# Quantised attention: one head in sixteen of the weights' transposes moved from DMA to TensorE

## The chip, the cores and the metric

The kernel runs on one core of a Trainium2 chip. The metric is the device time of one execution in microseconds (us). A core has five engines that run their own instruction streams and meet through semaphores: TensorE (PE, matmuls and transposes, writes to PSUM), VectorE (DVE), ScalarE (ACT), GpSimd (POOL) and SyncE (SP), which here only issues DMAs.

## What is computed

Two layers, each an attention and a mixture of experts. The change is in the attention of layer 1, which quantises its operands: the four batches of 256 tokens are one sequence in it, so that 1024 queries attend to 1024 keys, with 16 heads of 16 features:

```python
q = _fq_sym(q, axis=-1)            # integers -127..127 times a scale
k = _fq_sym(k, axis=-1)
v = _fq_sym(v, axis=2)
attn = jnp.einsum('bhqd,bhkd->bhqk', q, k)
attn = jax.nn.softmax(attn.astype(jnp.float32), axis=-1)
attn = _fq_unsigned(attn, axis=-1) # round(p / (max/255)) * (max/255)
out = jnp.einsum('bhqk,bhkd->bhqd', attn, v)
...
return out @ Wp + bp
```

Since every row of weights is rounded to 255 levels of its own maximum, the kernel computes exp(score - row maximum) * 255 straight into 16-bit integers 0 to 255.

## The kernel before

The tokens stand as NT = 8 tiles of P = 128; there are H = 16 heads, so `attend` walks over N = 128 steps, i = 16 t + h (query tile t, head h). One step of one head is a chain over all engines:

- `scores(i)` on TensorE (L2200): two matmuls of 512 columns give the scores of 128 queries against all 1024 keys, in one of three PSUM buffers `ps_s` of two banks each. It waits until the exp of step i - 3 has read its buffer (`exp_done`, i - 2), and for the query operand that GpSimd places (`q_ready`).
- VectorE takes the negated row maximum of the 1024 scores (`tensor_reduce`, L2264).
- GpSimd scales it to the exp's shift (L2171), and places the query operand of the same head of the next tile (`place_q`, L2150).
- ScalarE computes the exp with rounding to int16 and the row's sum (L2289), into one of six SBUF buffers `e`.
- SyncE issues one DMA transpose per step (L2161): 128 queries x 1024 keys, 16 bits each, become eight blocks of 128 keys x 128 queries in one of eight buffers `pT` (which lie in the tensors `vf` and `kf`; the trace uses these names). It waits for the exp, and for the transpose of four steps earlier to have landed (`n_turn` = 4 semaphores `turned`).
- `weigh(i)` on TensorE (L2220), eight matmuls that weigh the values with `pT`, accumulates all heads of a tile in `ps_o`. It is issued LAG_V = 6 steps after the scores of its step: at step i TensorE issues `scores(i)`, then `weigh(i - 6)`.

Semaphores are waited for in the order of the instruction streams, so a TensorE that waits for a transpose in `weigh` holds the scores behind it.

Beside this, once a tile: VectorE inverts the row sums of the tile before, after its reduction of head 2 (`invert`), TensorE turns them at head 3 (`turn_inv`, L2208, into `ps_inv`), ScalarE takes them out of PSUM (`take_inv`, L2280), and after its reduction of head 6 VectorE multiplies the finished tile of `ps_o` with them (`finish`, L2250); `weigh` of the next tile's head 0 waits for it. GpSimd makes a remainder of that product at head 10 (L2181) and adds a bias at head 12 (L2184).

The whole of `attend` is one block; the following stage starts on all engines once it is done.

Of the kernel before, what the change touches and what calls it, by code (L numbers as in the profile page):

```python
# [21 lines left out]
BF16 = mybir.dt.bfloat16  # L22
I16 = mybir.dt.int16
F16 = mybir.dt.float16
I32 = mybir.dt.int32
# [3 lines left out]
P = 128  # L29
B, S, D = 4, 256, 256  # L30
T = B * S
NT = T // P
NC = D // P
H, HD = 16, 16
HALF = 512
# [1184 lines left out]
class ExpertMemory:  # L1220
# [13 lines left out]
    def counted(self, c, name, last):  # L1234

        if name not in self.sems:
            self.sems[name], self.counts[name] = c.sem("moe_" + name), 0
        self.counts[name] += last
        return Counted(self.sems[name], self.counts[name] - last)


class Experts:
# [7 lines left out]
    def __init__(self, c, ctx, name, memory, order, spans, n_shared, first_slot, tails, n_m, n_a,  # L1250
# [12 lines left out]
        self.at = {step: i for i, step in enumerate(self.steps)}  # L1263
        self.N = len(self.steps)
        self.tails = tails(self.N)
        self.nth = [sum(p >= n_shared for p, h in self.steps[:i]) for i in range(self.N)]
        sb = lambda n, shape, dtype=F32: c.sb(f"{name}_{n}", shape, dtype, ctx=ctx)
# [13 lines left out]
        self.w_hi, self.w_lo = counted("w_hi", n_chunks), counted("w_lo", n_chunks)  # L1281
        self.gate_done, self.up_done = counted("gate_done", self.N), counted("up_done", self.N)
        self.silu_done, self.m_done = counted("silu_done", self.N), counted("m_done", self.N)
        self.routed_done = counted("routed_done", n_routed)
        self.a_hi, self.a_lo = counted("a_hi", self.N), counted("a_lo", self.N)
        self.down_done = counted("down_done", self.N)
# [811 lines left out]
def attend(c, a):  # L2098

    nc = c.nc  # L2100
    LAG_INV, LAG_V = 3, 6
    N = NT * H
    with ExitStack() as ctx:
        n_e, n_p, n_turn = 6, 8, 4
        e = [c.sb(f"qa_e{k}", [P, T], I16, ctx=ctx) for k in range(n_e)]

        pT = [x.bitcast(F16)[:, k * T:(k + 1) * T] for x in (c.vf[:].rearrange("p c t -> p (c t)"),
                                                             c.kf[:].rearrange("p t d -> p (t d)"))
              for k in range(4)]
# [8 lines left out]
        side = c.sb("qa_side", [P, 2], ctx=ctx)  # L2118
        dummy = c.sb("qa_dummy", [P, 1], ctx=ctx)
        ps_s = [c.ps(f"qa_s{k}", [P, T], ctx=ctx) for k in range(3)]  # L2120
        ps_inv = c.ps("qa_ps_inv", [P, NC, P], ctx=ctx)
        ps_o = c.ps("qa_o", [P, NC, P], ctx=ctx)
        unit_ready = c.sem("qa_unit_ready")
        side_ready = c.sem("qa_side_ready")
# [4 lines left out]
        shift_done = c.sem("qa_shift_done")  # L2129
        exp_done = c.sem("qa_exp_done")  # L2130
        turned = [c.sem(f"qa_turned{k}") for k in range(n_turn)]
        pv_done = c.sem("qa_pv_done")
        inv_done = c.sem("qa_inv_done")
        inv_turned = c.sem("qa_inv_turned")
        inv_taken = c.sem("qa_inv_taken")
# [4 lines left out]
        def tokens(t):  # L2140
            return slice(t * P, (t + 1) * P)

        def taken(engine, i):

            engine.wait_ge(turned[i % n_turn], i // n_turn * 16 + 16)

        def place_q(engine, t, heads, pairs, r):
            return engine.tensor_scalar(a.q_now[t % 2][:, heads, :], a.q_parts[:, pairs, tokens(t)], side[:, r:r + 1],  # L2150
                                        None, ALU.mult)

        with nc.Block() as block:

            @block.sync
            def _(sp):
                for i in range(N):
                    sp.wait_ge(exp_done, i + 1)
                    if i >= n_turn:
                        taken(sp, i - n_turn)  # L2160
                    sp.dma_start_transpose(pT[i % n_p].rearrange("p (n q) -> p n q", n=NT),  # L2161
                                           e[i % n_e][:].bitcast(F16)).then_inc(turned[i % n_turn], 16)

            @block.gpsimd
            def _(pool):
# [23 lines left out]
            @block.tensor  # L2189
            def _(pe):  # L2190
                def scores(i):
                    t, h = divmod(i, H)
                    if t == 0:
                        pe.wait_ge(q_first, 1)
                    else:
                        pe.wait_ge(q_ready, (t - 1) * H + h + 1)
                    if i >= 3:
                        pe.wait_ge(exp_done, i - 2)
                    for half in range(2):
                        ins = nc.tensor.matmul(ps_s[i % 3][:, half * HALF:(half + 1) * HALF], a.q_now[t % 2][:, h, :],  # L2200
                                               a.k_parts[:, h // 2, half * HALF:(half + 1) * HALF],
                                               start=True, stop=True)
                    ins.then_inc(s_done, 1)

                def turn_inv(t):
                    pe.wait_ge(inv_done, t + 1)
                    for ch in range(NC):
                        ins = nc.tensor.transpose(ps_inv[:, ch, :],  # L2208
                                                  inv[:, 8 * ch:8 * ch + 8, :].rearrange("p h d -> p (h d)"),
                                                  c.ident[:])  # L2210
                    ins.then_inc(inv_turned, 1)

                def weigh(i):
                    t, h = divmod(i, H)
                    ch, j = divmod(h, H // NC)
                    taken(pe, i)
                    if h == 0 and t > 0:
                        pe.wait_ge(o_taken, t)
                    for n in range(NT):
                        ins = nc.tensor.matmul(ps_o[:, ch, :], a.v_wide[n][:, ch, j * P:(j + 1) * P],  # L2220
                                               pT[i % n_p][:, n * P:(n + 1) * P], start=(j == 0 and n == 0),
                                               stop=(j == H // NC - 1 and n == NT - 1))
                    if h == H - 1:
                        ins.then_inc(pv_done, 1)

                for i in range(N + LAG_V):
                    t, h = divmod(i, H)
                    if i < N:
                        scores(i)
                    if i >= LAG_V and (h != LAG_V or t == 0):  # L2230
                        if h == LAG_V + 1 and t > 0:
                            weigh(i - LAG_V - 1)
                        weigh(i - LAG_V)
                    if h == LAG_INV and t > 0:
                        turn_inv(t - 1)

            @block.vector
            def _(dve):
                def invert(t):
                    dve.wait_ge(exp_done, (t + 1) * H)  # L2240
                    c.steps.on(dve).after(nc.vector.reciprocal(inv_one[:], total[:, t, :]))
                    nc.vector.tensor_copy(inv[:], inv_one[:].unsqueeze(2).to_broadcast([P, H, HD])
                                          ).then_inc(inv_done, 1)

                def finish(t):
                    dve.wait_ge(pv_done, t + 1)
                    dve.wait_ge(inv_taken, t + 1)
                    if t > 0:
                        dve.wait_ge(a_lo, t)
                    nc.vector.tensor_tensor(prod[:], ps_o[:], inv_t[:], ALU.mult).then_inc(o_taken, 1)  # L2250
                    dve.wait_ge(o_taken, t + 1)
                    nc.vector.tensor_copy(a.aT[0][:, :, tokens(t)], prod[:]).then_inc(a_hi, 1)

                for r in range(2):
                    for half in range(2):
                        nc.vector.memset(side[half * SLOT:(half + 1) * SLOT, r:r + 1],
                                         float(half == r)).then_inc(side_ready, 1)
                dve.wait_ge(side_ready, 4)
                place_q(nc.vector, 0, slice(0, H, 2), slice(0, NPAIR), 0)
                place_q(nc.vector, 0, slice(1, H, 2), slice(0, NPAIR), 1).then_inc(q_first, 1)  # L2260
                for i in range(N):
                    t, h = divmod(i, H)
                    dve.wait_ge(s_done, i + 1)
                    nc.vector.tensor_reduce(top[:, i % 4:i % 4 + 1], ps_s[i % 3][:], AX.X, ALU.max,  # L2264
                                            negate=True).then_inc(top_done, 1)
                    if h == 2 and t > 0:
                        invert(t - 1)
                    if h == LAG_V and t > 0:
                        finish(t - 1)
                invert(NT - 1)  # L2270
                finish(NT - 1)

# [306 lines left out]
```

## Time and profile before

| | |
|---|---|
| Time, median of 3 runs | 1206.83 us (1206.43 to 1207.28) |
| The profiled execution | 1201.99 us, span 1200.2 us, mean granted clock 0.958 |
| Busy, share of the span | PE 87%, DVE 64%, ACT 51%, POOL 29% |
| `attend`, first exp to last exp, start to start | 767.0 to 945.6 us |
| The exps (L2289) | 128 of 1202 ns, 153.0 us busy |
| The row maxima (L2264) | 128 of 1220 ns, 152.3 us busy |
| DMA transposes | 128, 2.8 us from issue to landing |
| DMA share, mean over the whole span | 29.6% of 16 engines |

Times are microseconds from the start of the span. In a group of a line's instructions, "busy" is their sum and "mean ns" that of one; the idle time after it is that of the engine just before these instructions, and the name behind the arrow is what ended it. The granted clock is TensorE's, as a share of its 2.4 GHz. Matmuls are pipelined: their durations overlap, and what one costs TensorE is the distance between starts.

### The profile page before, as it was taken

To read this page: it belongs to the slowest core of one execution; us is meant where nothing else is said; L and a number is where in the kernel's file an instruction comes from. 1 tells how busy PE (TensorE), PEld (TensorE's weight loads), DVE (VectorE), ACT (ScalarE), POOL (GpSimd) and SP (SyncE) were. 2 spreads that over 40 slices of the span, in tenths; PEclk is the share of its full clock that TensorE was granted. 3 is DMA by queue.
4 is the path that set the end of the run, shared out by engine and by line. 5 is a ranking of instruction groups with operands and counts; after the bars stand their busy time and mean duration, and the time that the engine had idled before them with its cause. 6 is when DMAs were issued, how large, how long until landed. Compare 5 with 4: busy or idle time off the path is not lost. (4 is left out here: it accounts for less than half of the span.)

```text
span 1200.2 us, 17337 instructions
## 1 busy us (share of the span) xinstructions
PE 1041.0 (87%) x5988; PEld 822.3 (69%) x5988; DVE 773.9 (64%) x1322; ACT 606.4 (51%) x1214; POOL 347.9 (29%) x501
## 2 busy tenths in 40 slices
PE   3999459999999998789999997687777696999997
PEld 1787338888888887567777775354444465888886
DVE  4699955665666665655665457789888575544454
ACT  4222046555655554733345444589898653333332
POOL 0122124222433232232312211276675242021200
PEclk9999769999999999989999999799999898999999
DMA  4000010011100100332333210389999723433321
GB/s 125 14 10 1 1 64 2 35 36 35 35 0 35 35 9 1 100 110 76 94 112 102 93 62 1 68 179 184 194 185 183 161 79 108 125 102 114 105 62 57
DMA packets 163107, 92.83 MB, mean 77 GB/s; under 512 B 140000, under 2 KB 141664, under 8 KB 162784
## 3 DMA queue, kind: packets, MB, share of 16 engines
q1 hardware_dynamic: 163040, 91.97, 29.6%
q8 instruction: 38, 0.62, 0.2%
q14 instruction: 29, 0.24, 0.1%
HBM read 57.07 MB, written 1.31 MB: 49 GB/s over the span
## 5 line engine op out<-in xcount | busy, mean ns | idle before, releaser
L2264 DVE TENSOR_REDUCE qa_top<-qa_s 128x1 f32<-128x1024 f32 x128 | 152.3, 1220 | 21.2 <-PE qa_s L2200 20.5
L2289 ACT ACTIVATE qa_e<-qa_s,qa_shift,kv_sq 128x1024 int16<-128x1024 f32 x128 | 153.0, 1202 | 22.2 <-POOL qa_shift L2171 21.1
L1333 POOL TENSOR_TENSOR moe_slot<-moe_raw,moe_slot 128x768 fp32r<-128x768 f32 x41 | 76.2, 1860 | 246.9 <-ACT moe_slot L1322 246.9
L2200 PE MATMUL qa_s<-kv_k_parts,hid 128*128 128x512 bf16 x256 | 79.1, 393 | 29.9 <-ACT qa_e L2289 23.4
L856 PE MATMUL ca_proj<-fT,ca_w 128*128 128x512 f32 x384 | 99.6, 407 | 3.2 <-DVE ca_w L966 3.2
L1363 PE MATMUL rb_moe_acc<-rb_moe_a,moe_slot 128*128 128x512 f32 x300 | 80.3, 405 | 11.5 <-DVE rb_moe_a L1409 11.3
L770 POOL TENSOR_TENSOR ca_e<-ca_e,ca_inv 128x128 f32<-128x128 f32 x64 | 25.6, 400 | 204.4 <-DVE ca_inv L1021 204.3
L1382 DVE TENSOR_TENSOR tb_moe_m<-tb_moe_ps_u,tb_moe_gated 128x512 f32<-128x512 f32 x48 | 33.2, 692 | 79.5 <-PE tb_moe_ps_u L1344 69.1
L856 PEld LDWEIGHTS ca_proj<-fT,ca_w 128*128 128x128 f32 x384 | 70.7, 192 | 18.2 <-DVE ca_w L966 3.6
L1382 DVE TENSOR_TENSOR rb_moe_m<-rb_moe_ps_u,rb_moe_gated 128x512 f32<-128x512 f32 x50 | 34.6, 691 | 72.3 <-PE rb_moe_ps_u L1344 44.7
L1344 PE MATMUL rb_moe_ps_g<-fT,moe_slot 128*128 128x512 f32 x300 | 80.7, 405 | 0.0
L1403 ACT ACTIVATE rb_moe_a<-rb_moe_m 128x512 fp32r<-128x512 f32 x50 | 31.5, 631 | 93.5 <-DVE rb_moe_m L1393 82.6
L1344 PE MATMUL rb_moe_ps_u<-fT,moe_slot 128*128 128x512 f32 x300 | 78.2, 396 | 0.0
L1363 PEld LDWEIGHTS rb_moe_acc<-rb_moe_a,moe_slot 128*128 128x128 f32 x300 | 56.6, 192 | 28.5 <-DVE rb_moe_a L1409 16.3
L1403 ACT ACTIVATE tb_moe_a<-tb_moe_m 128x512 fp32r<-128x512 f32 x48 | 30.1, 632 | 90.4 <-PE tb_moe_acc L1363 74.2
L2150 POOL TENSOR_SCALAR hid<-kv_q_parts,qa_side 128x128 bf16<-128x128 bf16 x112 | 67.9, 606 | 10.1
L1344 PEld LDWEIGHTS rb_moe_ps_u<-fT,moe_slot 128*128 128x128 f32 x300 | 56.3, 188 | 13.9 <-DVE rb_moe_m L1382 0.4
L1344 PEld LDWEIGHTS rb_moe_ps_g<-fT,moe_slot 128*128 128x128 f32 x300 | 56.5, 193 | 12.2
L902 PEld LDWEIGHTS ca_o<-ca_pT,ca_v 128*128 128x128 f32 x384 | 51.7, 189 | 13.3 <-DVE ca_oT L1005 6.3
L902 PE MATMUL ca_o<-ca_pT,ca_v 128*128 128x256 f32 (+1 forms) x384 | 53.8, 276 | 7.8 <-DVE ca_oT L1005 7.7
L881 PE MATMUL ca_s<-ca_k,ca_q 128*128 128x128 f32 (+1 forms) x384 | 59.1, 292 | 0.0
L1344 PE MATMUL tb_moe_ps_g<-fT,moe_slot 128*128 128x512 f32 x192 | 51.6, 404 | 8.4 <-POOL moe_slot L1333 8.4
(359 smaller groups left out, 2384.4 us busy)
## 6 DMA issues: line engine op xcount, KB each, us to landing
moe_raw<-in_rb_moe_w SPq DMA_DIRECT2D x25, 384.0 KB, 3.7
moe_raw<-in_tb_moe_w SPq DMA_DIRECT2D x24, 384.0 KB, 3.3
ca_raw<-in_ca_w SPq DMA_DIRECT2D x8, 768.0 KB, 4.2
tb_moe_rows<-tb_moe_routes SPq DMA_DIRECT2D x32, 192.0 KB, 2.8
rb_moe_rows<-rb_moe_routes SPq DMA_DIRECT2D x40, 128.0 KB, 2.9
tb_moe_rows<-tb_moe_routes SPq DMA_DIRECT2D x32, 128.0 KB, 2.9
ca_raw_o<-in_ca_wo SPq DMA_DIRECT2D x8, 256.0 KB, 2.6
tb_moe_rows<-tb_moe_routes SPq DMA_DIRECT2D x32, 64.0 KB, 2.7
```

Of the source, the lines that this page charges most:

```text
L856: ins = nc.tensor.matmul(b[:], w[x][:, m, ch, h * DH:(h + 1) * DH], c.fT[y][:, ch, half * HALF:(half + 1) * HALF], start=(n + ch == 0), st ...
L881: ins = nc.tensor.matmul(ps_s[k][:, c0:c0 + n_keys], qh[x][:, h, q0:q0 + P], kh[y][:, h, b * S:b * S + n_keys], start=False, stop=(tile == ...
L902: ins = nc.tensor.matmul(ps_o[:, h, q0:q0 + n_q], v[x][:, 2 * b + tile, h * DH:(h + 1) * DH], pT[k][y][:, c0:c0 + n_q], start=(tile == 0 a ...
L1333: self.c.nc.gpsimd.tensor_tensor(self.w(p, 1), self.memory.raw[p % 2][:], f32(self.w(p, 0)), ALU.subtract).then_inc(self.w_lo.sem, 1)
L1344: ins = nc.tensor.matmul(out, self.w(p, x)[:, c0:c0 + P], c.fT[y][:, ch, cols_of(h)], start=(n + ch == 0), stop=(n == 2 and ch == NC - 1))
L1363: ins = nc.tensor.matmul(self.acc[h][ch][:], self.w(p, x)[:, c0:c0 + P], self.a[j % self.n_a][y][:], start=(p == 0 and n == 0), stop=False ...
L1382: self.c.nc.vector.tensor_tensor(self.m[i % self.n_m][:], self.ps_u[:], self.gated[i % 2][:], ALU.mult).then_inc(self.m_done.sem, 1)
L1403: self.c.nc.scalar.activation(self.a[j % self.n_a][0][:], self.m[j % self.n_m][:], ACT.Copy).then_inc(self.a_hi.sem, 1)
L2150: return engine.tensor_scalar(a.q_now[t % 2][:, heads, :], a.q_parts[:, pairs, tokens(t)], side[:, r:r + 1], None, ALU.mult)
L2200: ins = nc.tensor.matmul(ps_s[i % 3][:, half * HALF:(half + 1) * HALF], a.q_now[t % 2][:, h, :], a.k_parts[:, h // 2, half * HALF:(half + ...
L2264: nc.vector.tensor_reduce(top[:, i % 4:i % 4 + 1], ps_s[i % 3][:], AX.X, ALU.max, negate=True).then_inc(top_done, 1)
L2289: nc.scalar.activation(e[i % n_e][:], ps_s[i % 3][:], ACT.Exp, bias=shift[:, i % 4:i % 4 + 1], scale=a.sq[:, t, h:h + 1], accum_out=total[ ...
```

## The change

Head 9 of each tile (`ON_PE` = 9; eight of the 128 steps) is no longer turned by a DMA. Its eight 128x128 blocks are turned by TensorE, into a PSUM bank of their own (`ps_turn`, which the turned inverses now share), and VectorE copies them to the same place `pT` as 512 32-bit words a row. TensorE does so at step h = 11, after `scores` and `weigh` of that step; VectorE copies at step h = 12, after its reduction. SyncE walks over the remaining 120 steps, with its four semaphores counted by the place in that list. Whoever waited for a transpose of head 9 now waits for `copied`. `turn_inv` waits for `copied` too, since it writes to the same bank, and `turn` for `inv_taken`.

```diff
+    ON_PE, LAG_T = 9, 2
+    by_dma = [i for i in range(N) if i % H != ON_PE]
...
-        ps_inv = c.ps("qa_ps_inv", [P, NC, P], ctx=ctx)
+        ps_turn = c.ps("qa_ps_turn", [P, HALF], ctx=ctx)
+        ps_inv = ps_turn[:, 0:NC * P].rearrange("p (c q) -> p c q", c=NC)
...
+        on_pe, copied = c.sem("qa_on_pe"), c.sem("qa_copied")
...
         def taken(engine, i):
-            engine.wait_ge(turned[i % n_turn], i // n_turn * 16 + 16)
+            if i % H == ON_PE:
+                engine.wait_ge(copied, i // H + 1)
+            else:
+                place = by_dma.index(i)
+                engine.wait_ge(turned[place % n_turn], place // n_turn * 16 + 16)
...
-                for i in range(N):
+                for place, i in enumerate(by_dma):
                     sp.wait_ge(exp_done, i + 1)
-                    if i >= n_turn:
-                        taken(sp, i - n_turn)
+                    if place >= n_turn:
+                        taken(sp, by_dma[place - n_turn])
                     sp.dma_start_transpose(pT[i % n_p].rearrange("p (n q) -> p n q", n=NT),
-                                           e[i % n_e][:].bitcast(F16)).then_inc(turned[i % n_turn], 16)
+                                           e[i % n_e][:].bitcast(F16)).then_inc(turned[place % n_turn], 16)
...
+                def turn(i):
+                    pe.wait_ge(exp_done, i + 1)
+                    if i >= H:
+                        pe.wait_ge(inv_taken, i // H)
+                    for n in range(NT):
+                        ins = nc.tensor.transpose(ps_turn[:].bitcast(BF16)[:, n * P:(n + 1) * P],
+                                                  e[i % n_e][:, n * P:(n + 1) * P].bitcast(BF16), c.ident_bf[:])
+                    ins.then_inc(on_pe, 1)
+
                 def turn_inv(t):
                     pe.wait_ge(inv_done, t + 1)
+                    pe.wait_ge(copied, t + 1)
...
                     if h == LAG_INV and t > 0:
                         turn_inv(t - 1)
+                    if i < N and h == ON_PE + LAG_T:
+                        turn(i - LAG_T)
...
+                def take_turned(i):
+                    dve.wait_ge(on_pe, i // H + 1)
+                    nc.vector.tensor_copy(pT[i % n_p].bitcast(I32), ps_turn[:].bitcast(I32)).then_inc(copied, 1)
...
                     if h == LAG_V and t > 0:
                         finish(t - 1)
+                    if h == ON_PE + LAG_T + 1:
+                        take_turned(i - LAG_T - 1)
```

## Rows read from the trace of the kernel before

**Rows 1.** Waits, 764 to 954 us: who waited for whom, us, times, longest.
```profile
ACT qa_e L2289 <- POOL qa_shift L2171: 21.1, 33, 3.5
```

**Rows 2.** Windows: length, busy PE, PEld, DVE, ACT, POOL; PEclk, DMA share, GB/s.
```profile
879.58:901.80 22.22, 16.80 (x162) 10.14 (x162) 20.02 (x21) 20.26 (x35) 15.32 (x34) 1.00 0.96 190
```

**Rows 3.** Line 2161, the transposes: ns min/median/max of an issue; landing.
```profile
L2161 SPq DMA_TRANSPOSE vf<-qa_e x64: 1231/1263/2437, 768.3 to 943.5; - x64
...
DMA to landing us min/median/max: 2.7/2.8/5.2
```

**Rows 4.** Timeline of SyncE's queue: start, us, what, how many; three stretches.
```profile
785.44 5.33 SPq L2161 DMA_TRANSPOSE kf<-qa_e  x4
...
836.23 6.26 SPq L2161 DMA_TRANSPOSE vf<-qa_e  x4
...
944.89 5.32 SPq L2161 DMA_TRANSPOSE kf<-qa_e  x4
```

**Rows 5.** Timeline of ScalarE: exps of heads 9 and 10, 9 to 11, 10 and 11.
```profile
823.41 1.19 ACT L2289 ACTIVATE qa_e<-qa_s,qa_shift,kv_sq 128x1024 int16<-128x1024 f32 x1
...
825.43 1.20 ACT L2289 ACTIVATE qa_e<-qa_s,qa_shift,kv_sq 128x1024 int16<-128x1024 f32 x1 [0.73 <-POOL qa_shift L2171]
...
914.77 1.19 ACT L2289 ACTIVATE qa_e<-qa_s,qa_shift,kv_sq 128x1024 int16<-128x1024 f32 x1
...
915.95 1.20 ACT L2289 ACTIVATE qa_e<-qa_s,qa_shift,kv_sq 128x1024 int16<-128x1024 f32 x1
...
917.63 1.20 ACT L2289 ACTIVATE qa_e<-qa_s,qa_shift,kv_sq 128x1024 int16<-128x1024 f32 x1 [0.39 <-POOL qa_shift L2171]
...
938.80 1.20 ACT L2289 ACTIVATE qa_e<-qa_s,qa_shift,kv_sq 128x1024 int16<-128x1024 f32 x1
...
940.73 1.20 ACT L2289 ACTIVATE qa_e<-qa_s,qa_shift,kv_sq 128x1024 int16<-128x1024 f32 x1 [0.63 <-POOL qa_shift L2171]
```

**Rows 6.** Timeline of TensorE at 822.7: idle time before it and its releaser.
```profile
822.72 0.62 PE L2220 MATMUL qa_o<-vf,moe_v 128*128 128x128 f16 x8 [1.28 <-DMA vf<-qa_e]
```

**Rows 7.** Timeline, end of the stage: last exp, last group of `weigh`.
```profile
945.61 1.19 ACT L2289 ACTIVATE qa_e<-qa_s,qa_shift,kv_sq 128x1024 int16<-128x1024 f32 x1
...
951.76 0.62 PE L2220 MATMUL qa_o<-kf,moe_v 128*128 128x128 f16 x8 [0.72 <-DMA kf<-qa_e]
```

**Rows 8.** Timeline of TensorE before the stage; line 1856, VectorE's copies from PSUM.
```profile
741.54 0.61 PE L1839 MATMUL rb_moe_ps_u<-ident_bf,kv_rows 128*128 128x128 bf16 x8
741.98 0.61 PE L1839 MATMUL rb_moe_acc<-ident_bf,kv_rows 128*128 128x128 bf16 x8
...
L1856 DVE COPY kv_q_parts<-rb_moe_ps_g x2: 684/688/692, 745.7 to 760.7; 128x1024 bf16<-128x1024 bf16 x2
```

**Rows 9.** Timeline of tile 6, heads 11 to 13, all engines.
```profile
915.64 3.60 DVE L2264 TENSOR_REDUCE qa_top<-qa_s 128x1 f32<-128x1024 f32 x3
...
916.20 0.59 PE L2200 MATMUL qa_s<-kv_k_parts,hid 128*128 128x512 bf16 x2
...
919.30 0.73 POOL L2184 TENSOR_TENSOR x_res<-x_res,kv_bias_p 128x256 f32<-128x256 f32 x1
...
920.11 0.27 POOL L2171 TENSOR_SCALAR qa_shift<-qa_top,kv_sq 128x1 f32<-128x1 f32 x1
```

**Rows 10.** A window at the lower clock; TensorE; exps of heads 7 and 8, tiles 1, 6.
```profile
796.26:799.67 3.41, 3.41 (x27) 2.86 (x28) 1.97 (x3) 2.49 (x4) 1.50 (x3) 0.50 1.01 192
...
796.24 1.87 PE L2220 MATMUL qa_o<-vf,moe_v 128*128 128x128 f16 x16 [0.55 <-DVE qa_prod L2250]
...
797.95 1.20 ACT L2289 ACTIVATE qa_e<-qa_s,qa_shift,kv_sq 128x1024 int16<-128x1024 f32 x1 [0.50 <-POOL qa_shift L2171]
...
800.62 1.20 ACT L2289 ACTIVATE qa_e<-qa_s,qa_shift,kv_sq 128x1024 int16<-128x1024 f32 x1 [1.37 <-POOL qa_shift L2171]
...
912.14 1.20 ACT L2289 ACTIVATE qa_e<-qa_s,qa_shift,kv_sq 128x1024 int16<-128x1024 f32 x1 [0.50 <-POOL qa_shift L2171]
...
913.57 1.20 ACT L2289 ACTIVATE qa_e<-qa_s,qa_shift,kv_sq 128x1024 int16<-128x1024 f32 x1
```

## The prediction

> **What bounds the kernel now.** I read the stage's waits first, then the tiles' windows, then the queue of transposes, then single heads. Only `attend` is touched: 128 heads (eight tiles of 16), 767.0 to 952.4 us of the trace, and everything after it starts when it ends. In the waits of the stage ScalarE idles for 21.1 us, nominally for GpSimd's small shift [rows 1], which itself only follows the scores. A tile takes about 22.2 us [rows 2], in which ScalarE is busy for 20.26, VectorE for 20.02 and the DMA engines for a 0.96 share: no single engine is far ahead, so the question is which one ends last.
>
> The queue of transposes answers it. One issue takes 1.26 us and lands 2.8 us after it starts [rows 3]. Back to back, four take 5.33 us, that is (5.33 - 1.26) / 3 = 1.355 us each, and now and then a group takes longer, 6.26 us [rows 4]. A head of exps costs ScalarE only 1.18 to 1.20 us where nothing holds it [rows 5]. So the queue falls behind and TensorE, which issues in order, meets a transpose that has not landed: at 822.72 `weigh` begins after 1.28 us of waiting for the DMA, right in front of a pair of score matmuls [rows 6]. The exp that this holds starts 825.43 - 823.41 = 2.02 us after its predecessor; the same two heads in an undisturbed tile are 915.95 - 914.77 = 1.18 apart, so this stall is worth 0.84 us [rows 5]. I compared every head's interval with that of the same head in undisturbed tiles and found seven such stalls: 0.84, 0.64, 1.26, 0.65, 0.79, 1.35 and, the last, (940.73 - 938.80) - (917.63 - 915.95) = 0.25 us [rows 5]: 5.8 us together. At the end the queue is behind too: the last exp ends at 945.61 + 1.19 = 946.80, the last transpose is issued at 944.89 + 5.32 - 1.26 = 948.95 [rows 4, 7], 2.15 us later, where a queue that keeps up needs 0.1 to 0.3. The last `weigh` begins at 951.76 [rows 7], as that transpose lands. Without the seven stalls a tile would take 22.2 - 0.65 = 21.6 us; the queue needs 16 x 1.355 = 21.7 plus its slow groups. The two are close, and that limits what the change can give.
>
> **What it removes.** Eight of 128 transposes leave the queue: 8 x 1.355 = 10.8 us of queue time, the most that can be won. It is not what will be won, since the exps don't run that fast. Per tile the queue then needs 15 x 1.355 = 20.3 us, plus a slow group (about 0.9 us, 6.26 against 5.33 [rows 4]), 21.3 together, against 21.6 for the engines. So it keeps up, and a slow group delays one landing by 1 to 2 us, which the lag of six heads between exp and `weigh` should take. I take 5.8 - 0.6 = 5.2 us from the stalls (0.6 left for slow groups that meet a head with little room; ends 3.5 and 5.8) and 1.8 us at the end (ends 1.0 and 2.0): 7.0 us.
>
> **What it adds on TensorE.** `turn`: eight 128x128 bf16 transposes a tile at head 11, after `weigh` and ahead of the scores of head 12. The same operation on the same sizes stands in the trace just ahead of the stage: eight in 0.61 us, the next eight 0.44 us after them [rows 8]. Price 0.44 us a tile. Its wait for the exp of head 9 is the one that the scores of head 12 have anyway, `copied` and `inv_taken` are met long before, and behind it are queued only those scores.
>
> Weighed against it, the Trainium skill, page "VectorE: DVE Perf Modes", section "The three transpose paths", gives 390 ns for one 128x128 transpose on TensorE and 1309 ns by DMA. By that figure eight would cost 3.1 us instead of 0.44, and the sum would turn to slower; rows 8 speak against it for transposes in a row. It is rival 4.
>
> **What it adds on VectorE.** One copy a tile of 128x512 int32 from PSUM, after the reduction of head 12 and ahead of that of head 13. Not in the trace in this form; the nearest is the copy of as many bytes from PSUM, 128x1024 bf16, 0.69 us [rows 8]. I take 0.69 (ends 0.55 and 0.8).
>
> **What of this lies on the path.** The loop over heads (scores, reduction, shift, exp, and scores again three heads on) has almost no room: VectorE and ScalarE both give one head in 1.2 us. Where work is added, then, is everything. Head 13 has cover now. VectorE's reductions of heads 11 to 13 run from 915.64 for 3.60 us and are done at 919.24, but the shift of head 13 comes only at 920.11, because GpSimd first adds the bias, 919.30 + 0.73 = 920.03 [rows 9]. After the change: scores of head 12 at 916.20 + 0.44 = 916.64, their end and the reduction 0.6 us later (the pair takes 0.59), 917.25 to 918.45; copy until 919.2; reduction of head 13 until 920.4; shift at 920.5 instead of 920.11. Of 0.44 + 0.69 = 1.13 us added, 0.4 stays, and I carry 0.35 as head 14 gives a little back. That is for tiles 1 to 7; in tile 0 GpSimd has less to do and the loop starts tighter: between 0.35 and 1.13, taken at 0.7. Cost 0.7 + 7 x 0.35 = 3.15 us (ends 0 and 8 x 1.13 = 9.0). If the cover is gone, 9.0 is the price.
>
> **TensorE's clock.** In the middle of the stage the granted clock fell from 1.00 to 0.50 (2.4 to 1.2 GHz) twice, the first time from 796.26, as TensorE came out of a wait for VectorE's `finish`; such a stretch makes an exp 800.62 - 797.95 = 2.67 us late against 913.57 - 912.14 = 1.43 undisturbed: 1.24 us each [rows 10]. The change doesn't touch that wait, so I leave two; one more or one less is 1.24 us.
>
> **Sum.** 7.0 - 3.15 = 3.85 us less. The profiled execution took 1201.99 us (span 1200.2) and would take 1198.1. The median of the runs is 1206.83, 4.8 us above the profiled one; the difference is taken over: 1206.83 - 3.85 = 1203.0 us. Its own range, with one clock stretch more or less and the ends above, is 1200.5 to 1205.5.
>
> **The rivals.**
> 1. All added work is hidden behind GpSimd and behind waits: cost 0, gain 7.0, 1199.8 us. For it: head 11 in tiles 1 to 7 also waits for GpSimd. Against it: the 0.4 us worked out from rows 9.
> 2. The cover isn't there: all 9.0 us are paid against 7.0 won, 1208.8 us, no change that can be told. For it: a loop with so little room passes every delay on. Against it: the bias add in rows 9. It includes the case that the skipped slot brings the queue nothing.
> 3. Slower, by the clock: around the turn TensorE falls to 1.2 GHz in each tile. Price as in rows 10, 1.24 us, eight times: 1203.0 + 9.9 = 1212.9. It decides from (3.85 + 2.4) / 1.24, five extra stretches, on. Against it: the turn adds work to TensorE where it had some, and takes waits away. The Trainium skill, page "TensorE: Matmul & The Clock Gate", section "Part 4: PE-mode transpose", says that a transpose does not count as activity for the clock; this is the rival that it would bring.
> 4. The transposes don't stream: each waits for the one before. One alone lasts 0.61 - 7/8 x 0.44 = 0.22 us by rows 8, eight of them 1.8 us in place of 0.44; 1.3 us more in each of eight tiles, 10.6 us, gives 1213.6. It decides from 0.8 us more in a tile on; against it stand rows 8 themselves.
>
> **How the numbers follow.** Forecast 0.56, rival 1 0.15, rival 2 0.19, rival 3 0.06, rival 4 0.04. About 0.2% (2.4 us) is what a measurement can tell. Of the forecast three quarters lie below 1204.4, the rest within; rival 1 is faster; rival 2 is within in four of five; rivals 3 and 4 are slower. Faster 0.42 + 0.15 = 0.57, same 0.14 + 0.16 = 0.30, slower 0.13. The range takes in rival 1 and most of rival 2: 1199.0 to 1208.5.
>
> **What would show it.** 120 transposes instead of 128; the last one issued within 0.5 us of the last exp's end; next to no exp late behind a landing; eight VectorE copies of about 0.69 us; the first to the last exp 178.6 us now, 176 to 177 after; the shift of head 13 about 0.4 us later within its tile. Wrong it would be if the copy took over 1 us, if the queue were still behind at the end, if its slow groups came more often, or if TensorE's clock fell in more or fewer stretches.

## The result and the profile after

The changed kernel took 1196.95 us (median of 5 runs, 1195.88 to 1199.80) against 1206.43 us of the kernel before (5 runs, 1203.83 to 1207.28): ratio 0.993, 95% interval 0.9913 to 0.9947, 8.4 us less by the ratio, 9.5 by the medians. Forecast were 3.85 us less and, at the low end, 1199.0. The direction was right and the size too small by more than half.

The profiled execution of after took 1198.74 us, its span 1197.0. The page's groups for the stage:

```profile
L2317 ACT ACTIVATE qa_e<-qa_s,qa_shift,kv_sq 128x1024 int16<-128x1024 f32 x128 | 153.1, 1203 | 17.6 <-POOL qa_shift L2181 16.4
L2290 DVE TENSOR_REDUCE qa_top<-qa_s 128x1 f32<-128x1024 f32 x128 | 151.6, 1218 | 13.4 <-PE qa_s L2210 13.0
```

ScalarE's idle time for the shift fell from 21.1 [rows 1] to 16.4 us. The line views of `qa_e`, one of the kernel before, one of after (first and last start stand behind the durations), give the length of the stage:

```profile
L2289 ACT ACTIVATE qa_e<-qa_s,qa_shift,kv_sq x128: 1192/1203/1227, 767.0 to 945.6; 128x1024 int16<-128x1024 f32 x128
```

```profile
L2317 ACT ACTIVATE qa_e<-qa_s,qa_shift,kv_sq x128: 1193/1204/1222, 771.0 to 945.4; 128x1024 int16<-128x1024 f32 x128
L2171 SPq DMA_TRANSPOSE kf<-qa_e x64: 1231/1260/2755, 777.9 to 947.5; - x64
L2171 SPq DMA_TRANSPOSE vf<-qa_e x56: 1231/1262/2458, 772.4 to 941.1; - x56
L2220 PE MATMUL qa_ps_turn<-ident_bf,qa_e x64: 219/219/230, 784.9 to 939.0; 128*128 128x128 bf16 x64
```

120 transposes are left and 64 blocks go over TensorE. The way from the first to the last exp was 945.6 - 767.0 = 178.6 us and is 174.4 now. But the stage begins 4.0 us later in the trace of after, though nothing ahead of it was changed: 2.5 us of that arise between 462 and 485 us and 0.9 by 520 us, where layer 0's attention ends and its experts begin, and where TensorE's clock fell in other stretches; the part behind the stage was 2.0 us shorter, in the same way. So one profile of each does not tell the size of the change, and the windows are read tile by tile below. Those of after, from the first exp of a tile to that of the next (columns as in rows 2):

```profile
793.00:814.66 21.66, 17.22 (x170) 10.78 (x170) 20.37 (x22) 20.21 (x34) 15.41 (x34) 1.00 0.93 186
814.66:836.33 21.67, 17.16 (x170) 10.90 (x170) 20.38 (x22) 20.22 (x35) 15.41 (x34) 1.00 0.92 173
836.33:858.16 21.83, 16.81 (x170) 10.80 (x170) 20.28 (x22) 20.21 (x34) 15.47 (x35) 1.00 0.96 187
858.16:880.43 22.27, 17.45 (x172) 10.64 (x170) 20.50 (x22) 20.38 (x37) 15.35 (x34) 1.00 0.98 182
880.43:902.09 21.66, 16.89 (x168) 10.68 (x169) 20.37 (x22) 20.20 (x34) 15.41 (x34) 1.00 0.95 172
902.09:925.06 22.97, 18.72 (x176) 12.21 (x173) 20.49 (x22) 20.23 (x34) 15.41 (x34) 0.93 0.96 183
```

Against 22.22 of rows 2, an undisturbed tile is 21.66 us with 0.35 us more of VectorE in it. Two tiles without a stretch at the lower clock are longer, 21.83 and 22.27 us; in the second of them a landing still holds exps, as TensorE's timeline shows:

```profile
870.74 0.62 PE L2240 MATMUL qa_o<-kf,moe_v 128*128 128x128 f16 x8 [0.86 <-DMA kf<-qa_e]
```

The last tile shown has a stretch at the lower clock (0.93 in the mean) and is 1.31 us longer.

### The profile page after: what moved, and what is told of

Its sections match the earlier page's. It is cut to its first block and busy times, and to the rows that moved or that the text cites. A ratio compares the mean times of both kernels' runs of the same rounds, so it can differ in the third digit from the quotient of the medians.

```text
span 1197.0 us, 17472 instructions
## 1 busy us (share of the span) xinstructions
PE 1044.5 (87%) x6052; PEld 828.4 (69%) x6052; DVE 777.4 (65%) x1330; ACT 607.2 (51%) x1214; POOL 348.9 (29%) x501
## 3 DMA queue, kind: packets, MB, share of 16 engines
HBM read 57.07 MB, written 1.31 MB: 49 GB/s over the span
## 5 line engine op out<-in xcount | busy, mean ns | idle before, releaser
L2317 ACT ACTIVATE qa_e<-qa_s,qa_shift,kv_sq 128x1024 int16<-128x1024 f32 x128 | 153.1, 1203 | 17.6 <-POOL qa_shift L2181 16.4
L443 PE MATMUL ha_psS<-ha_qk_prod,ident_sb 128*128 128x256 f32 x256 | 59.0, 391 | 0.0
```

The costliest lines, as they stand in the source:

```text
L2317: nc.scalar.activation(e[i % n_e][:], ps_s[i % 3][:], ACT.Exp, bias=shift[:, i % 4:i % 4 + 1], scale=a.sq[:, t, h:h + 1], accum_out=total[ ...
```

## The experiments

In all runs below, "chain" is the way from the first to the last exp in that run's profile. Times are medians, ratios are against the kernel before on the same chip, with the 95% interval. The theory at the start, A: the gain is made inside the stage; the added work is dearer on paper than on the chip, and part of the gain is TensorE's clock.

**The changed kernel again** (no edit).

> The changed kernel once more, for a second profile and for the spread. Theory A (the gain is made inside the stage: fewer exps held by a landing, and an added cost of 0.1 to 0.2 us a tile instead of the 0.35 forecast): first to last exp 173 to 175.5 us as in the first profile (174.4), time 1195 to 1200. Theory B (the gain beyond 5.5 us is TensorE's clock elsewhere, in stretches that fall differently from execution to execution): the distances outside the stage differ between the two profiles of this same kernel by 1 to 4 us.

Measured: 1196.7 us against 1204.5, ratio 0.994 (0.9917 to 0.9964). Its profile:

```profile
L2317 ACT ACTIVATE qa_e<-qa_s,qa_shift,kv_sq x128: 1192/1203/1222, 767.8 to 939.8; 128x1024 int16<-128x1024 f32 x128
...
767.82:789.59 21.77, 16.46 (x132) 9.56 (x134) 19.43 (x18) 19.74 (x32) 14.56 (x33) 0.80 0.76 156
...
811.24:832.89 21.65, 16.80 (x167) 10.90 (x170) 20.36 (x22) 20.20 (x35) 15.32 (x34) 1.00 0.92 174
832.89:854.54 21.65, 16.71 (x167) 10.89 (x170) 20.36 (x22) 20.20 (x35) 15.32 (x34) 1.00 0.93 192
854.54:876.19 21.65, 16.83 (x167) 10.90 (x170) 20.36 (x22) 20.20 (x34) 15.33 (x34) 1.00 0.90 183
```

A chain of 172.0 us, a first tile of 21.77 and six of 21.64 to 21.67: no exp is held by a landing, and after the first tile the clock doesn't fall. It lies one microsecond below the range that I gave. Theory B holds beside it: the stage began at 767.8 here and at 771.0 in the first profile of the same kernel, and what follows the stage differs by 2.8 us.

**The price alone.** All 128 steps by DMA, and head 9 turned and copied as well, to a place that nobody reads.

```diff
-    by_dma = [i for i in range(N) if i % H != ON_PE]
+    by_dma = list(range(N))
...
-                    nc.vector.tensor_copy(pT[i % n_p].bitcast(I32), ps_turn[:].bitcast(I32)).then_inc(copied, 1)
+                    nc.vector.tensor_copy(scratch[:], ps_turn[:].bitcast(I32)).then_inc(copied, 1)
```

ScalarE also waits here for the turn of head 9 before it writes over its exps, since TensorE reads them too.

> All 128 DMA transposes stay, and head 9 is also turned on TensorE and copied by VectorE to a place nobody reads. Theory A: the queue still sets the pace, so most of the added work vanishes in its waits; first to last exp 178 to 181 us against 178.6 before, heads 11 to 14 of an undisturbed tile 0.1 to 0.2 us longer, time within 3 us of before. Rival (the loop over heads passes everything on, 0.35 us a tile or more, and only the first profile was lucky): 181 to 187 us, time 3 to 9 us longer than before.

Measured: 1206.25 us against 1204.5, ratio 1.0013 (1.0002 to 1.0023), chain 952.3 - 771.9 = 180.4 us, with two stretches at the lower clock. As A said: work that costs TensorE 0.44 and VectorE 0.6 us in each of eight tiles adds 1.6 us by the ratio, while the queue is full.

**The relief alone.** Head 9 is turned by nobody; its `weigh` takes what head 1 left in the buffer, so this head's part of the attention is not computed.

```diff
-                    if i < N and h == ON_PE + LAG_T:
-                        turn(i - LAG_T)
...
-                    if h == ON_PE + LAG_T + 1:
-                        take_turned(i - LAG_T - 1)
```

> Head 9 of each tile is neither turned by DMA nor by TensorE: its weigh reads what head 1 left, so the output of that head is not the reference's. This is the relief of the queue without its price. Theory A: stalls gone as in the changed kernel and nothing added: first to last exp 172.5 to 174 us, 0.5 to 1.5 us less than the changed kernel, time 1194 to 1199. Rival of the prediction (the added work costs 3 us): 171 to 172 us, 3 us less than the changed kernel.

Measured: 1198.6 us, ratio 0.9942 (0.9927 to 0.9957), chain 944.1 - 768.7 = 175.4 us. Neither theory had that: less work, and no faster than the changed kernel. Its windows say why (tiles 0, 2 and 3; the granted clock is the third number from the end):

```profile
768.69:790.13 21.44, 16.18 (x124) 9.18 (x126) 19.16 (x17) 19.69 (x32) 14.57 (x33) 0.79 0.78 154
...
812.97:834.43 21.46, 16.21 (x159) 10.56 (x162) 19.94 (x21) 20.15 (x34) 15.33 (x34) 1.00 0.89 185
834.43:857.27 22.84, 17.53 (x159) 11.70 (x162) 20.02 (x21) 20.26 (x34) 15.32 (x34) 0.93 0.95 170
```

A tile of this kernel is 21.46 us, 0.19 less than with turn and copy. That is the price of head 9 in a tile from the middle of the stage, measured; the first and the last tile are dearer (further down). But in every second tile TensorE fell to 1.2 GHz for 3.4 us, at 798.0, 842.4, 886.8 and 931.2, which costs 1.38 us each time.

**Another place.** Head 2 in place of head 9.

```diff
-    ON_PE, LAG_T = 9, 2
+    ON_PE, LAG_T = 2, 2
```

> As the changed kernel, but head 2 is turned instead of head 9: TensorE turns it at head 4, VectorE copies after the reduction of head 5, where GpSimd's bias add and remainder give no cover. If the cover by GpSimd is what keeps the price small: 0.5 to 1.1 us more in each tile, first to last exp 178 to 183 us, time 4 to 8 us longer than the changed kernel. If the price is small wherever the work stands: 174 to 176 us and the same time.

Measured: 1209.4 us against 1204.5, ratio 1.0039 (1.0023 to 1.0056), chain 181.8 us: slower than the kernel before, though only the place differs from the changed kernel. It is 12.7 us above the changed kernel's 1196.7, where I gave 4 to 8: besides the place itself the chain holds four stretches at the lower clock, hence a run further down that takes them out.

**The kernel before again** (no edit).

> The kernel before once more, for a second profile. Theory A (two thirds of what the exps gained are stalls behind a landing, and a third is TensorE's clock, which falls in the middle of the stage twice before and once or not at all after): first to last exp 177 to 180 us, one to three stretches at 1.2 GHz within it, five to eight exps held by a landing. Theory C (the clock's part was an accident of two profiles): no stretch or one, 176 to 177.5 us.

Measured: 1204.0 us, ratio to the other runs of before 0.9996. Chain 949.7 - 768.7 = 181.0 us, four stretches at the lower clock (798.0, 873.1, 890.1, 944.8) against two in the first profile. The chain lies one microsecond above my range, the first profile of before was a short one, and theory A could keep its clock so far.

**Idle work against the clock.** Three runs with the same filler: transposes of the identity that nobody reads, where TensorE waits for `finish`.

```diff
+                    if i < N and t > 0 and h in (LAG_V, LAG_V + 1):
+                        fill(t, 8 if h == LAG_V else 6)
```

In the kernel without head 9's transposes:

> As the run in which head 9 isn't turned at all (its output not the reference's), with 14 idle 128x128 transposes a tile put on TensorE at heads 6 and 7, where it otherwise waits for VectorE's finish. Theory A: without the four stretches at 1.2 GHz first to last exp 169.5 to 170.5 us against 175.4 (8 tiles of 21.47), which makes the price of turn and copy 172.0 - 170.0 = 2.0 us for all eight. If it isn't the idle time at heads 5 to 7 that brings the clock down: the four stretches stay and so do 175 us.

Measured: 1197.6 us, ratio 0.9925 (0.9897 to 0.9952), chain 173.25 us. All four stretches are gone with 14 transposes a tile, in one profile of each kernel. But 170 us did not come. The first three tiles take 21.45 and 21.46 us, then the queue is behind (13 slow issues, 9.9 us, see the table further down):

```profile
812.42:833.88 21.46, 16.61 (x172) 11.49 (x176) 19.94 (x21) 20.15 (x35) 15.33 (x34) 1.00 0.94 175
833.88:856.03 22.15, 17.05 (x173) 11.22 (x176) 19.70 (x21) 20.15 (x35) 15.38 (x35) 1.00 0.96 184
856.03:877.72 21.69, 17.52 (x175) 11.06 (x176) 19.96 (x21) 20.25 (x37) 15.26 (x34) 1.00 0.95 185
877.72:900.10 22.38, 16.46 (x172) 10.92 (x176) 19.82 (x21) 20.21 (x34) 15.32 (x34) 1.00 0.94 176
```

In the changed kernel:

> The changed kernel with the same 14 idle transposes a tile at heads 6 and 7. Theory A: never a stretch at 1.2 GHz in the middle of the stage, first to last exp 172.0 us, time 0 to 2 us shorter than the changed kernel. Rival: TensorE is close enough to its limit that the filler delays scores, 173 to 176 us.

Measured: 1198.2 us, ratio 0.9954 (0.9934 to 0.9973), chain 942.3 - 768.6 = 173.7 us, no stretch in it. Nothing is won. The chain lies in the rival's range, but not by its mechanism: the first tile with filler in it takes 21.65 us, as without. The later ones take 21.77 to 22.22 us, with landings that hold exps again:

```profile
790.41:812.06 21.65, 17.99 (x181) 11.61 (x184) 20.36 (x22) 20.20 (x35) 15.33 (x34) 1.00 0.89 185
...
899.61:921.83 22.22, 17.06 (x181) 11.61 (x184) 20.51 (x22) 20.21 (x35) 15.32 (x34) 1.00 1.03 183
```

In the kernel before:

> All 128 steps turned by DMA as before, with 14 idle 128x128 transposes a tile on TensorE at heads 6 and 7; this takes the clock out of the comparison with the changed kernel (fill_after showed no stretch at 1.2 GHz in the stage, first to last exp 173.65 us). Theory A: no stretch either, first to last exp 175 to 178 us, held by the full queue alone: the queue's part is then 2 to 4 us of the gain and the rest, 2 to 4 us, is the clock's. Rival (the clock has no part, the whole 6 us are the queue's): 179 to 181 us, the same as before.

Measured: 1206.4 us against 1206.55, ratio 1.0002 (0.9978 to 1.0025), chain 949.3 - 768.8 = 180.5 us with one stretch, which began at 887.0, right after TensorE had waited 1.80 us for a landing, where there is no filler. Theory A falls here in one part: a third of the gain was to be the clock's, and with the clock nearly out of it the kernel before is as slow as ever. The rival holds, the queue alone sets its time.

**The place, with the clock taken out.** Head 2 as above, and 8 idle transposes at head 7.

> Head 2 turned in place of head 9, with 8 idle transposes a tile at head 7. Without the four stretches at 1.2 GHz of the run head_2 its tiles should all take 22.4 to 22.5 us, 0.8 more than 21.65, and first to last exp 177 to 178.5 us: the price of the place without cover, with the clock taken out. If the 0.8 us a tile came with the clock: 172 to 174 us.

Measured: 1202.3 us, ratio 0.9968 (0.9949 to 0.9988), chain 948.7 - 771.4 = 177.3 us, as expected:

```profile
771.39:793.19 21.80, 16.05 (x135) 9.54 (x134) 19.53 (x18) 19.75 (x32) 14.65 (x33) 0.92 0.71 146
793.19:815.66 22.47, 17.62 (x178) 11.45 (x178) 20.54 (x22) 20.27 (x35) 15.41 (x34) 1.00 0.88 185
815.66:838.12 22.46, 17.62 (x178) 11.45 (x178) 20.53 (x22) 20.27 (x34) 15.42 (x34) 1.00 0.93 166
```

Uncovered, a head costs 22.47 - 21.46 = 1.01 us in a tile from the middle of the stage. In the first tile it is only 21.80 - 21.44 = 0.36 us, at a granted clock of 0.92 against 0.79; why so little stays open. So the cover decides how much the change is worth, not whether it is worth anything: uncovered, but without the stretches, it still saves 0.3%.

**Head 7 in place of head 9** (`ON_PE, LAG_T = 7, 2`).

> Head 7 turned in place of head 9: TensorE at head 9, VectorE's copy after the reduction of head 10, where GpSimd makes the remainder (0.72 us) from tile 1 on and holds the shift of head 11. Cover theory: as cheap as head 9 in tiles 1 to 7, 21.6 to 21.8 us a tile, and dearer in tile 0, where nothing covers it, 22.2 to 22.5; first to last exp 172 to 175 us; time within 2 us of the changed kernel. Rival (only the bias add at head 12 covers): 22.2 to 22.5 in every tile, 176 us and more.

Measured: 1199.4 us against 1206.55, ratio 0.9951 (0.9931 to 0.9972), chain 942.8 - 767.7 = 175.1 us with one stretch:

```profile
767.67:789.92 22.25, 17.03 (x134) 9.53 (x134) 19.52 (x18) 19.78 (x33) 14.56 (x33) 0.80 0.82 155
789.92:811.80 21.88, 17.00 (x170) 10.85 (x170) 20.42 (x22) 20.26 (x35) 15.33 (x34) 1.00 0.89 177
```

21.88 - 21.46 = 0.42 us a tile, and 22.25 - 21.44 = 0.81 in tile 0, where GpSimd makes no remainder: the remainder covers as well, somewhat less than the bias add.

**Two heads**, 7 and 9, with the semaphores counted over both and `turn` waiting for the copy before it.

```diff
-    ON_PE, LAG_T = 9, 2
-    by_dma = [i for i in range(N) if i % H != ON_PE]
+    ON_PE, LAG_T = (7, 9), 2
+    by_dma = [i for i in range(N) if i % H not in ON_PE]
+    by_pe = [i for i in range(N) if i % H in ON_PE]
```

> Heads 7 and 9 both turned on TensorE, 112 DMA transposes. If the queue no longer holds anything in the changed kernel, the second head only costs: 0.2 us a tile and about 0.8 in tile 0, first to last exp 173 to 176 us, the queue idle for 14 us or more, time 0 to 3 us longer than the changed kernel. Rival (the queue's slow transposes still hold exps, as in fill_skip and fill_after): 171 to 172.5 us and 1 to 2 us shorter.

Measured: 1200.2 us against 1206.55, ratio 0.9953 (0.9932 to 0.9973), chain 177.3 us with one stretch, above both ranges that I gave. Its undisturbed tiles are 22.09 us, 0.63 above 21.46, about the sum of 0.42 and 0.19; I had given 0.2 for the second head. The queue stands still for 18.4 us and nothing is won by it, since the loop sets the pace.

**The last two steps on TensorE too.**

```diff
+    LAST = (N - 2, N - 1)
+    by_dma = [i for i in range(N) if i % H != ON_PE and i not in LAST]
...
+                    if i - 4 in LAST:
+                        turn_last(i - 4)
...
+                take_last(N - 2)
                 invert(NT - 1)
+                take_last(N - 1)
                 finish(NT - 1)
```

> The changed kernel, with the last two steps of all (126 and 127) turned on TensorE as well, in PSUM banks that the scores have left. At the end no other work is waiting, and the way from the last exp's end to the last weigh is 0.9 to 1.2 us of queue and 2.8 us of landing now; turn and copy take 0.6 and 0.7. Expected: last weigh begins 1.5 to 2 us after the last exp's end instead of 3.7 to 3.9, time 1.5 to 2.5 us shorter than the changed kernel. Rival: what ends the stage is the inverse of the row sums (invert, turn_inv, take_inv), less than 1 us won.

Measured: 1197.05 us, ratio 0.9931 (0.9907 to 0.9955), the same as the changed kernel (0.994). The timeline of its end:

```profile
944.99 1.20 ACT L2337 ACTIVATE qa_e<-qa_s,qa_shift,kv_sq 128x1024 int16<-128x1024 f32 x1
945.15 0.62 PE L2231 MATMUL qa_s<-ident_bf,qa_e 128*128 128x128 bf16 x8 [0.90 <-ACT qa_e L2337]
...
946.73 0.62 PE L2251 MATMUL qa_o<-kf,moe_v 128*128 128x128 f16 x8 [0.96 <-DMA kf<-qa_e]
947.18 0.87 PE L2231 MATMUL qa_s<-ident_bf,qa_e 128*128 128x128 bf16 x8
...
948.09 0.69 DVE L2286 COPY kf<-qa_s 128x512 int32<-128x512 int32 x1 [1.11 <-PE qa_s L2231]
...
949.13 1.86 PE L2251 MATMUL qa_o<-kf,moe_v 128*128 128x128 f16 x16
```

and of SyncE's queue, the issues of steps 124 and 125:

```profile
942.20 3.67 SPq L2175 DMA_TRANSPOSE kf<-qa_e  x2
```

The last exp ends at 944.99 + 1.20 = 946.19, but the turn of its step starts only at 947.18. In TensorE's stream it stands behind `weigh` of step 124, which waited until 946.73 for a transpose issued at 942.20: 4.5 us, where 2.8 is usual. The copy is then done at 948.8, the last two `weigh` start at 949.1, and they run at half the clock (16 matmuls in 1.86 us, which take 1.05 at the full one). Neither my expectation nor its rival: there is no gain to be seen, and what this version gives without the late landing stays open.

**What the queue does, over all runs.** From the rows of SyncE's queue in each trace: the number of issues, the time between the first and the last, the excess of all issues that took more than 1.37 us over the usual 1.26, and the time in which the queue stood still, that is all gaps beyond 0.1 us between an issue's end and the next one. 1.355 us per issue is from rows 4.

```
kernel                     issues  first to last  (n-1) x 1.355  slow issues  idle
before                      128       180.6          172.1       11,  7.4      1.1
before again                128       181.4          172.1       10,  8.2      1.1
before, filler              128       182.5          172.1       12,  9.3      1.1
price alone                 128       181.3          172.1       12,  7.0      2.2
after                       120       175.1          161.2       10,  8.0      6.1
after again                 120       173.1          161.2       10,  6.3      5.7
after, filler               120       174.8          161.2       12, 10.5      3.1
relief alone, filler        120       173.9          161.2       13,  9.9      2.8
two heads                   112       177.5          150.4       11,  9.3     18.4
```

In each line the time at 1.355 us per issue, the excess of the slow issues and the idle time add up to the time from the first to the last issue within 0.7 us. With 128 issues and nothing turned the queue stands still for 1.1 us in all, in three gaps ahead of the same three issues in each run: its own work is the stage. With 120 it can be nearly full again: 2.8 and 3.1 us idle in the two runs with filler, where the slow issues came to 9.9 and 10.5 us. So after the change the queue and the loop lie close together, and the slow issues of an execution decide. Whether the pace of 1.355 us is set by the issuing or by the 16 DMA engines behind it, whose share was 0.87 to 1.03 in the tiles of before from the second on, was not separated. Two rows of the queue, of before again, eight of the 128 issues: four at the usual pace, and four with a slow one among them.

```profile
861.84 5.33 SPq L2161 DMA_TRANSPOSE vf<-qa_e  x4
867.26 6.60 SPq L2161 DMA_TRANSPOSE kf<-qa_e  x4
```

## Why the prediction was wrong

**"The queue of transposes bounds" was right, and wasn't taken at its word.** The working had the row for it (16 x 1.355 us plus a slow group, 22.6 us a tile). The step that failed is "I take 5.8 - 0.6 = 5.2 us from the stalls": it took as the gain not the difference between the queue and the loop but the stalls that one execution showed: seven, 5.8 us, less 0.6. The right sum goes from bound to bound. Before: 172.1 + 8.3 of slow issues (mean of three) + 1.1 idle = 181.5 us between first and last issue. After, in its two profiles, the loop is the bound: first exp to last 172.0 us where nothing disturbs, 173.2 in the mean, and 174.1 between first and last issue. That is 7.4 us less. The stage of the first profile, 178.6 us, was a short one of its kind; before again it was 181.0. The last of the seven stalls was also read too small: it was compared with tile 6, but in the last tile, where GpSimd places no queries, the exp after head 10 follows 934.18 - 932.86 = 1.32 us behind it where nothing holds it (rows below). The stall is then 1.93 - 1.32 = 0.6 us, and the seven are 6.1.

**The stretches at the lower clock.** I left two of 1.24 us in the sum for both kernels. In the kernel before they cost nothing that shows: two, four, one and two of them stand beside chains of 178.6, 181.0, 180.5 and 180.4 us, since the queue that is behind goes on working meanwhile. In the changed one there was one and none, and the one costs its full 1.31 us. The forecast chain still held 2.5 us of it where the two profiles of after hold 0.7 in the mean.

**The price of turn and copy** was put at 3.15 us and is 0.33 + 6 x 0.19 + 0.8 = 2.3, the 0.33 being 21.77 - 21.44 in tile 0 and the 0.8 the last tile's (below). The mechanism was right, one term was mis-sized. The same heads as in rows 9, in the changed kernel's second profile:

```profile
803.11 0.62 PE L2220 MATMUL qa_ps_turn<-ident_bf,qa_e 128*128 128x128 bf16 x8
803.57 0.59 PE L2210 MATMUL qa_s<-kv_k_parts,hid 128*128 128x512 bf16 x2
804.20 1.23 DVE L2290 TENSOR_REDUCE qa_top<-qa_s 128x1 f32<-128x1024 f32 x1 [0.33 <-PE qa_s L2210]
...
805.34 0.68 DVE L2269 COPY vf<-qa_ps_turn 128x512 int32<-128x512 int32 x1
...
805.94 3.47 DVE L2290 TENSOR_REDUCE qa_top<-qa_s 128x1 f32<-128x1024 f32 x3
...
806.44 0.72 POOL L2194 TENSOR_TENSOR x_res<-x_res,kv_bias_p 128x256 f32<-128x256 f32 x1
...
807.25 0.26 POOL L2181 TENSOR_SCALAR qa_shift<-qa_top,kv_sq 128x1 f32<-128x1 f32 x1
```

The turn delays the scores by 803.57 - 803.11 = 0.46 us (forecast 0.44), so transposes do stream and rival 4 falls. The copy lasts 0.68 us (forecast 0.69), yet it begins before the reduction ahead of it has ended, and the next reduction starts 0.60 us after it: from reduction to reduction it adds 805.94 - 804.20 - 1.2 = 0.54 us to the loop's pace of 1.2. I had priced TensorE's work by the distance between starts and VectorE's by its duration. Full price then 0.46 + 0.54 = 1.0 us, as head 2 shows (1.01). GpSimd's bias add ends at 806.44 + 0.72 = 807.16, the reduction of head 13 at 805.94 + 1.2 = 807.14, and the shift follows at 807.25: the cover is used to the last, and 0.8 of 1.0 us is hidden, where I had hidden 0.78 of 1.13.

The last tile I had counted among the covered ones, and it isn't. GpSimd has no queries of a next tile to place there, so it is through with the bias at 935.78 + 0.73 = 936.51, and the shift of head 13 comes 0.66 us later, held by VectorE. Exps of heads 10, 11 and 14 and GpSimd, after again:

```profile
932.86 1.20 ACT L2317 ACTIVATE qa_e<-qa_s,qa_shift,kv_sq 128x1024 int16<-128x1024 f32 x1
934.18 1.20 ACT L2317 ACTIVATE qa_e<-qa_s,qa_shift,kv_sq 128x1024 int16<-128x1024 f32 x1
...
935.78 0.73 POOL L2194 TENSOR_TENSOR x_res<-x_res,kv_bias_p 128x256 f32<-128x256 f32 x1
937.17 0.26 POOL L2181 TENSOR_SCALAR qa_shift<-qa_top,kv_sq 128x1 f32<-128x1 f32 x1 [0.66 <-DVE qa_top L2290]
...
938.66 1.20 ACT L2317 ACTIVATE qa_e<-qa_s,qa_shift,kv_sq 128x1024 int16<-128x1024 f32 x1
```

Exps of heads 10 and 14 of the last tile without turn and copy (relief alone, with filler):

```profile
935.81 1.20 ACT L2317 ACTIVATE qa_e<-qa_s,qa_shift,kv_sq 128x1024 int16<-128x1024 f32 x1
...
940.81 1.20 ACT L2317 ACTIVATE qa_e<-qa_s,qa_shift,kv_sq 128x1024 int16<-128x1024 f32 x1
```

From head 10 to head 14 it is 938.66 - 932.86 = 5.80 us against 940.81 - 935.81 = 5.00: the last tile pays 0.8.

**The end of the stage.** I expected 1.8 us from a queue that has caught up. From the end of the last exp to the end of the last `weigh` it was 5.6, 4.0 and 5.9 us in the three profiles with all 128 by DMA and nothing turned (before, before again, with filler), 5.2 in the mean, and 4.6 and 5.0 after: 0.4 us won. A slow issue fell among the last four transposes in both profiles of after (in the second, 6.43 us for the four from 937.05, where 5.33 is usual). The last transpose went out 0.9 and 1.2 us after the end of the last exp, where I had given 0.5 as the sign; and the 2.15 us of the first profile of before, on which the 1.8 rested, were 0.55 in the second.

**The stalls** mostly went. After again has none, its tiles are 21.64 to 21.67 us. The first profile of after still has (21.83 - 21.66) + (22.27 - 21.66) = 0.8 us of them, where I had left 0.6; with the filler the chain was 173.7 - 172.0 = 1.7 us above the undisturbed one. The "slow groups" came about as often as I took them, and the lag of six heads takes most of them, not all.

**The base.** The forecast added its difference to 1206.83 us, the median of three runs; over 26 and 35 runs the kernel before had 1204.35 and 1206.55.

**The rivals.** Rival 1 (all hidden, 7.0 us won) had the size nearly right and the reason only in part: 2.3 us are paid. Rival 2 (cover gone) is head 2's case: 0.4% slower than before with its four stretches at the lower clock, 0.3% faster without them. Rival 3, the clock at the turn, did not occur: the one stretch inside the chain in the two profiles of after, from 909.9 us, began at head 6. The Trainium skill, page "TensorE: Matmul & The Clock Gate", section "Part 4: PE-mode transpose", says that a transpose doesn't count as busy for the clock in the way that a matmul does. The traces speak against it: the filler, which is nothing but transposes, took four stretches down to none in the kernel without head 9's transposes, in one profile of each.

**The terms beside each other.** Chains of 180.0 (mean of 178.6, 181.0 and 180.5) and 173.2 us with a price of 2.3 make 9.1 us of relief, clock included, where 5.2 was forecast: + 3.9. Price 2.3 instead of 3.15: + 0.85. End 0.4 instead of 1.8: - 1.4. 3.85 + 3.9 + 0.85 - 1.4 = 7.2 us, and the ratio's interval is 6.4 to 10.5 us. What may be beyond 7.2 lies outside the stage, where the profiles differ by 3 to 4 us without any change, and stays open.

## What to carry to other kernels

Where a queue is full, the gain from relieving it is the queue's own time minus the next bound's, not the sum of the stalls in one trace; add up its issues, its slow ones and its idle time, and see whether they fill the stage. In a loop without room, price every added instruction by the distance between starts on its engine, and put it where another engine already ends last: the same work cost 0.19, 0.42 or 1.01 us a tile by its place alone, 0.8 where the covering work was missing in the last tile, and at the dearest the change, clock stretches included, was slower than no change. Take more than one profile of a kernel before sizing what is under one percent of its time.

## What the runs showed of the hardware

- DMA transposes of 128 x 1024 16-bit elements from SBUF to SBUF go out one per 1.355 us, and in every run 10 to 13 of the issues took 0.1 to 1.8 us longer, mostly about 16 us apart, with 112, 120 or 128 transposes alike. Their landings come up to 2.4 us late. What causes them wasn't tried.
- Idle transposes of TensorE, 14 in a tile of 21.5 us at the place where it waits, kept its clock at 2.4 GHz where without them it fell in every second tile (one profile of each). In the kernel before the same filler left one stretch, after a wait of 1.80 us at another place.
- The kernel with less work, without turn and copy and without filler, had a tile of 21.46 us and lost the clock in every second one; in the changed kernel's two profiles, of 21.65 us a tile, it fell once. Whether the turn's own activity does this or only the length of the tile was not separated.
